# Reordering the steps of a software pipeline: attention with an FP4 feed-forward block on one core

### What is the reference?

```
x = x + xattn(ctx, layernorm(x), bias, seq_len)     # softmax((Q K^T) / sqrt(8) + b + mask) V
x = x + ffn(layernorm(x), w_gate, w_up, w_down)

def fp4_quant_dequant(x):                            # along the last dim, blocks of 16
    scale = maximum(max(abs(xb)) / 6.0, 1e-12)
    xn = xb / scale
    return GRID[searchsorted(MID, abs(xn))] * sign(xn) * scale

gate = fp4_linear(x, w_gate)
y = fp4_linear(x, w_up)
return fp4_linear(silu(gate) * y, w_down)
```

### Which lines change?

On VectorE the ln1 stats move ahead of `x_all`, and the ln1 aggregation behind the block maxima (`G_AMAX`); `o_inv` stands between `G_SCALE` and `G_INV`, `o_norm` behind `G_INV`, and the second maximum behind both. On TensorE the two transposes of `o_cols` move from behind the turn of q to ahead of the second product group. On ScalarE the copies into `v_pad` move from the end of the step to ahead of `gq_t`, and the copy of `k_rows` ahead of the tanh. The 60 filler products ahead of the first step go, and the 20 in each of steps -1 to 1 become 50, in five places; step -2 gets 20.

```diff
--- before.py
+++ after.py
@@ -420,6 +420,13 @@
                     wait(act, pv_done, n + 1)
                     wait(act, o_turned, n)
                     copy(o_cols[:, :], o_ps[:, 0, :]).then_inc(o_kept, 1)
+                n = t
+                if here(n):
+
+                    wait(act, pv_done, n - 1)
+                    v = kv_all[:, n, U:2 * U].rearrange("p (i e c d) -> p i e c d", e=2, c=CH, d=DH)
+                    copy(v_places(n % 2)[:, :, 0, :, 0:DH], v[:, :, 0])
+                    copy(v_places(n % 2)[:, :, 1, :, 16:16 + DH], v[:, :, 1]).then_inc(v_laid, 1)
                 if t == 2:
 
                     act.wait_ge(w_turned, 2)
@@ -451,18 +458,18 @@
 
                     wait(act, grid_vec[G_SCALED], n + 1)
                     nc.scalar.activation(g_abs[:, :], g_scaled[:, :], ACT.Abs, scale=ROUND_FACTOR).then_inc(grid_abs, 1)
+                n = t + 2
+                if here(n):
+
+                    wait(act, k_turned, n + 1)
+                    wait(act, st_done[1], n - 2)
+                    copy(k_rows[:, n % 3], rows_ps[:, :, :]).then_inc(k_kept, 1)
                 n = t - 3
                 if here(n):
 
                     wait(act, gate_done, n + 1)
                     wait(act, ffn_vec[F_GATE], n)
                     nc.scalar.activation(th[:, :], gate_ps[:, 0:I], ACT.Tanh, scale=0.5).then_inc(tanh_done, 1)
-                n = t + 2
-                if here(n):
-
-                    wait(act, k_turned, n + 1)
-                    wait(act, st_done[1], n - 2)
-                    copy(k_rows[:, n % 3], rows_ps[:, :, :]).then_inc(k_kept, 1)
                 if t == 0:
 
                     act.wait_ge(w_vec[G_SCALED], 1)
@@ -481,13 +488,6 @@
                     if n == 0:
                         act.wait_ge(mask_vec, 8)
                     copy(k_split[:, n % 2, :, 3, 0:2], bm_parts[:, n, :].bitcast(F32).unsqueeze(1).broadcast_to((P, H, 2))).then_inc(k_bias, 1)
-                n = t
-                if here(n):
-
-                    wait(act, pv_done, n - 1)
-                    v = kv_all[:, n, U:2 * U].rearrange("p (i e c d) -> p i e c d", e=2, c=CH, d=DH)
-                    copy(v_places(n % 2)[:, :, 0, :, 0:DH], v[:, :, 0])
-                    copy(v_places(n % 2)[:, :, 1, :, 16:16 + DH], v[:, :, 1]).then_inc(v_laid, 1)
 
             run_steps(act, step)
 
@@ -584,12 +584,6 @@
                     wait(dve, down_done, n - 1)
                     wait(dve, grid_vec[G_SCALED], n + H_LAG)
                     nc.vector.scalar_tensor_tensor(g_in[:, U:G], gated[:, :], 0.5, up_ps[:, 0:I], ALU.mult, ALU.mult).then_inc(ffn_vec[F_H], 1)
-                n = t - 6
-                if here(n):
-
-                    wait(dve, down_done, n + 1)
-                    wait(dve, up_done, upto(n + H_LAG + 1))
-                    nc.vector.tensor_tensor(x_all[:, n, :], down_ps, x_all[:, n, :], ALU.add).then_inc(out_vec, 1)
                 n = t + 4
                 if here(n):
 
@@ -597,6 +591,27 @@
                         dve.wait_ge(x_loaded[FIRST_OF[n]], 16)
                     wait(dve, ln1_vec[LN_AGGR], n)
                     nc.vector.bn_stats(ln1_stats[:, :], x_all[:, n, :]).then_inc(ln1_vec[LN_STATS], 1)
+                n = t - 6
+                if here(n):
+
+                    wait(dve, down_done, n + 1)
+                    wait(dve, up_done, upto(n + H_LAG + 1))
+                    nc.vector.tensor_tensor(x_all[:, n, :], down_ps, x_all[:, n, :], ALU.add).then_inc(out_vec, 1)
+                if t == -2:
+                    dve.wait_ge(w_loaded, 16 * 5)
+                    w_step(G_AMAX, G_SCALE, G_INV)
+                n = t - 2
+                if in_grid(n):
+
+                    if here(n):
+                        wait(dve, xn_act, n + 1)
+                    if here(n - H_LAG):
+                        wait(dve, ffn_vec[F_H], n - H_LAG + 1)
+                    wait(dve, grid_vec[G_SCALED], n)
+                    grid(n, G_AMAX)
+                n = t + 4
+                if here(n):
+
                     if n == 0:
                         dve.wait_ge(pool_const, CONSTANTS)
                     wait(dve, ln1_vec[LN_STATS], n + 1)
@@ -604,31 +619,23 @@
                     nc.vector.bn_aggr(ln_mv[:, LN1, :], ln1_stats[:, :]).then_inc(ln1_vec[LN_AGGR], 1)
                 if t == -4:
                     masks()
-                if t == -2:
-                    dve.wait_ge(w_loaded, 16 * 5)
-                    w_step(G_AMAX, G_SCALE, G_INV)
                 n = t - 2
                 if in_grid(n):
 
-                    if here(n):
-                        wait(dve, xn_act, n + 1)
-                    if here(n - H_LAG):
-                        wait(dve, ffn_vec[F_H], n - H_LAG + 1)
-                    wait(dve, grid_vec[G_SCALED], n)
-                    grid(n, G_AMAX)
                     grid(n, G_SCALE)
-                    grid(n, G_INV)
-                n = t + 1
-                if here(n):
-
-                    wait(dve, scores_done[1], n + 1)
-                    nc.vector.tensor_reduce(neg_max[:, HC:H], scores, AX_X, ALU.max, negate=True).then_inc(max_vec[MAX1], 1)
                 n = t - 1
                 if here(n):
 
                     wait(dve, o_turned, n + 1)
                     wait(dve, res_vec[O_NORM], n)
                     nc.vector.reciprocal(o_inv[:, :].rearrange("p (m c) -> p m c", c=CH), o_heads[:, :, :, DH]).then_inc(res_vec[O_SUM], 1)
+                n = t - 2
+                if in_grid(n):
+
+                    grid(n, G_INV)
+                n = t - 1
+                if here(n):
+
                     wait(dve, res_vec[O_SUM], n + 1)
                     wait(dve, res_vec[O_RES], n)
                     nc.vector.tensor_tensor(o_norm[:, :].rearrange("p (m c d) -> p m c d", c=CH, d=DH), o_heads[:, :, :, 0:DH],
@@ -637,12 +644,20 @@
                 n = t + 1
                 if here(n):
 
+                    wait(dve, scores_done[1], n + 1)
+                    nc.vector.tensor_reduce(neg_max[:, HC:H], scores, AX_X, ALU.max, negate=True).then_inc(max_vec[MAX1], 1)
+                n = t + 1
+                if here(n):
+
                     wait(dve, max_vec[MAX1], n + 1)
                     nc.vector.tensor_copy(part(n % 3, 0), nm).then_inc(max_vec[NM_H], 1)
+                if t == -1:
+                    w_step(G_SCALED)
+                n = t + 1
+                if here(n):
+
                     wait(dve, max_vec[NM_H], n + 1)
                     nc.vector.tensor_tensor(part(n % 3, 1), nm, part(n % 3, 0).bitcast(F32), ALU.subtract).then_inc(max_vec[NM_L], 1)
-                if t == -1:
-                    w_step(G_SCALED)
                 n = t - 2
                 if in_grid(n):
                     grid(n, G_SHIFTED)
@@ -723,12 +741,16 @@
                     wait(pe, qm_kept, m + 1)
                     wait(pe, exp_done[0], m + 1)
                 scores_and_turned(n, m, 0)
+                if -1 <= t < 2:
+                    keep_busy(10)
                 n = t
                 if here(n):
 
                     wait(pe, max_vec[NM_L], n + 1)
                     wait(pe, k_kept, upto(n + 2))
                     turn(q_split[:, n % 3], qm_turned)
+                if -1 <= t < 2:
+                    keep_busy(10)
                 n = t - 6
                 if here(n):
 
@@ -764,6 +786,13 @@
                     for c in range(1 + IC):
                         last = nc.tensor.transpose(gq_ps[:, c * P:(c + 1) * P], gq[:, c * P:(c + 1) * P], ident_f[:, :])
                     last.then_inc(gq_turned, 1)
+                n = t - 1
+                if here(n):
+
+                    wait(pe, o_kept, n + 1)
+                    for c in range(CH):
+                        last = nc.tensor.transpose(o_ps[:, 1, c * P:(c + 1) * P], o_cols[:, c * P:(c + 1) * P], ident_f[:, :])
+                    last.then_inc(o_turned, 1)
                 n, m = t + 1, t
                 if here(n):
 
@@ -779,13 +810,8 @@
                     wait(pe, qm_kept, n - 1)
                     wait(pe, k_kept, n)
                     turn(q_split[:, n % 3], q_turned)
-                n = t - 1
-                if here(n):
-
-                    wait(pe, o_kept, n + 1)
-                    for c in range(CH):
-                        last = nc.tensor.transpose(o_ps[:, 1, c * P:(c + 1) * P], o_cols[:, c * P:(c + 1) * P], ident_f[:, :])
-                    last.then_inc(o_turned, 1)
+                if -2 <= t < 2:
+                    keep_busy(10)
                 n = t - 3
                 if here(n):
 
@@ -804,10 +830,9 @@
                     wait(pe, ffn_vec[F_H], n)
                     wait(pe, out_vec, n - H_LAG)
                     nc.tensor.matmul(up_ps[:, 0:I], gq_t[:, 0, :], w_up_t[:, 0:I], start=True, stop=True).then_inc(up_done, 1)
-                if -1 <= t < 2:
-                    keep_busy(20)
-
-            keep_busy(60)
+                if -2 <= t < 2:
+                    keep_busy(10)
+
```

(18 more changed lines are left out.)

### What does the profiler show before the change?

One profiled execution on the slowest core, in us unless ns is written; L12 is line 12 of the kernel. 1 busy time (PEld: TensorE's weight loads), 2 busy tenths in 40 slices (PEclk: granted clock), 3 DMA queues, 4 the chain that ended last, 5 costly groups with the idle time before them and its releaser, 6 DMA issues.

```text
span 296.9 us, 8924 instructions
## 1 busy us (share of the span) xinstructions
PE 244.0 (82%) x3081; PEld 182.5 (61%) x3081; DVE 251.3 (85%) x610; ACT 227.8 (77%) x490; POOL 183.1 (62%) x368
## 2 busy tenths in 40 slices
PE   5577678889999998999999999999999999874843
PEld 5466556556666666666666666666666666653532
DVE  5454857999999999999999999999999999867560
ACT  2325688999999999999999999999999998662320
POOL 5723547666666677776666766666666675565321
PEclk9857997999999999999999999999999999999775
DMA  5994000000000000000000000000000000000000
GB/s 132 321 333 140 3 1 2 2 0 2 21 3 19 2 19 4 12 9 4 20 2 19 2 21 2 18 3 22 2 18 2 20 2 20 2 18 20 2 18 18
DMA packets 11580, 9.51 MB, mean 32 GB/s; under 512 B 720, under 2 KB 10768, under 8 KB 11536
## 3 DMA queue, kind: packets, MB, share of 16 engines
q1 hardware_dynamic: 11536, 8.95, 10.1%
HBM read 6.85 MB, written 2.10 MB: 30 GB/s over the span
## 4 chain that ended last, share of the span: by engine, by line
DVE 40%; issue 34%; PE 10%; POOL 9%; ACT 3%; DMA 1%; DVEq 1%; POOLq 1%; SPq 0%; ACTq 0%
DVE neg_max L578 7%; DVE g_inv L536 6%; DVE gated L668 4%; PE s_ps L689 3%; DVE o_norm L634 3%; DVE o_inv L631 3%; DVE ln_stats L654 2%; DVE g_inv L543 2%; POOL gq L319 2%; DVE q_split L643 2%; DVE x_all L592 2%; POOL ln_pow L362 2%; PE rows_ps L679 2%; DVE g_scale L541 2%; DVE ln_stats L599 2%
## 5 line engine op out<-in xcount | busy, mean ns | idle before, releaser
L689 PEld LDWEIGHTS s_ps<-k_rows,q_rows 26*128 26x128 f32 x512 | 34.7, 191 | 28.3 <-ACT k_rows L381 19.5
L689 PE MATMUL s_ps<-k_rows,q_rows 26*128 26x128 f32 x512 | 43.8, 289 | 6.8 <-DVE neg_max L578 2.9
L334 POOL TENSOR_TENSOR g_scaled<-g_in,g_inv 128x480 f32<-128x480 f32 x34 | 34.2, 1006 | 21.3 <-DVE g_inv L543 21.3
L578 DVE TENSOR_REDUCE neg_max<-s_ps 128x8 f32<-128x1024 f32 x32 | 39.0, 1218 | 6.3 <-PE s_ps L689 6.3
L625 DVE TENSOR_REDUCE neg_max<-s_ps 128x8 f32<-128x1024 f32 x32 | 39.1, 1221 | 5.3 <-PE s_ps L689 5.3
L679 PE MATMUL rows_ps<-ident_f,q_split 128*128 128x128 f32 x256 | 42.8, 291 | 0.2 <-DVE q_split L643 0.2
L693 PE MATMUL st_ps<-qm_rows,k_rows 28*128 28x128 f32 x512 | 42.5, 283 | 0.0
L381 ACT ACTIVATE gq_t<-gate_ps 128x512 f32<-128x512 f32 x34 | 20.3, 598 | 26.8 <-PE gate_ps L765 26.8
L358 POOL TENSOR_TENSOR ln_var<-ln_mv,eps 128x2 f32<-128x2 f32 x37 | 15.5, 419 | 38.4 <-DVE ln_mv L657 37.2
L765 PE MATMUL gate_ps<-ident_f,gq 128*128 128x128 f32 x136 | 23.4, 297 | 18.7 <-POOL gq L319 18.7
L319 POOL TENSOR_TENSOR gq<-g_grid,g_scale 128x480 f32<-128x480 bf16 x34 | 34.1, 1004 | 6.3 <-DVE g_grid L551 6.3
(11 more groups left out here) (93 smaller groups left out, 598.4 us busy)
## 6 DMA issues: line engine op xcount, KB each, us to landing
kv_all<-in_ctx_dram SPq DMA_DIRECT2D x1, 3072.0 KB, 20.4
out_dram<-x_all SPq DMA_DIRECT2D x16, 128.0 KB, 1.8
kv_all<-in_ctx_dram SPq DMA_DIRECT2D x1, 768.0 KB, 6.4
x_all<-in_x_dram SPq DMA_DIRECT2D x1, 384.0 KB, 4.6
kv_all<-in_ctx_dram SPq DMA_DIRECT2D x1, 256.0 KB, 3.6
w_raw<-in_L_ffn_w_down_dram SPq DMA_DIRECT2D x1, 176.0 KB, 3.8
x_all<-in_x_dram SPq DMA_DIRECT2D x1, 128.0 KB, 2.1
w_raw<-in_L_ffn_w_gate_dram SPq DMA_DIRECT2D x1, 128.0 KB, 3.4
```

The lines of the kernel that those rows point to most:

```text
L334: nc.gpsimd.tensor_tensor(blocks(g_scaled[:, :]), blocks(g_in[:, :]), each_block(g_inv[:, :]), ALU.mult).then_inc(grid_vec[G_SCALED], 1)
L578: nc.vector.tensor_reduce(neg_max[:, 0:HC], scores, AX_X, ALU.max, negate=True).then_inc(max_vec[MAX0], 1)
L689: last_s = nc.tensor.matmul(s_ps[:, e, i, :], q_rows[at, n % 2, i, :], k_rows[at, n % 3, i, :], start=True, stop=True)
```

### What were the times without the change?

| what | value |
|---|---|
| time, median of 3 runs | 299.77 us (298.85 to 300.45) |
| the profiled execution's own time | 298.73 us |
| its span | 296.9 us |
| VectorE (DVE) busy | 251.3 us, 85% |
| TensorE (PE) busy | 244.0 us, 82% |
| ScalarE (ACT) busy | 227.8 us, 77% |
| GpSimd (POOL) busy | 183.1 us, 62% |
| stretch 60 to 150 us: DVE, PE, ACT, POOL busy | 87.43, 80.68, 82.10, 62.55 us |
| granted TensorE clock, 0 to 37 / 37 to 60 / 60 to 265 us | 0.82 / 0.93 / 1.00 |
| start of the second maximum (line 625) in two steps | 149.09 and 156.62 us, so one step is 7.53 us |

### What happened to the run time?

Change in run time: +1.5%.

The kernel after takes 304.4 us (median of 4 runs, 303.95 to 305.8), the kernel before 299.4 us: a ratio of 1.0153, 95% interval 1.0119 to 1.0187. The change makes the kernel slower by 1.5%. Now and then a run falls into a slower state; medians and ratios here leave out two of 19 runs and one of 13 of the kernel before (304.82 to 305.09 us) and one of four of the kernel in which only the o transposes moved (346.39 us).

The account below looks back on a forecast made before the run. The prediction took VectorE to bound the middle, with two cross-engine loops nearly as long keeping the step at 7.5 to 7.6 us; with 0.5 us gained from fillers it forecast 299.3 us, 80% range 293.5 to 303 us.

Parts of the forecast that it names:

- The kernel is bound by VectorE where it works back to back: Middle steps: VectorE's nearly gapless operations last 7.53 us a step, with TensorE and ScalarE idle under a microsecond.
- VectorE's sum falls to about 7.2 us: VectorE's own work per step: falls from 7.53 us, net three times about 0.12 us, by separating dependent operations.
- The four parted pairs: On VectorE: stats and aggr, amax and scale, scale and inverse, o_inv and o_norm; the change separates these dependent neighbours.
- Two loops across engines hold the step at 7.5 to 7.6 us: Middle steps: cross-engine loops of about 7.5 and 7.55 us keep VectorE's expected 11 us gain from appearing.
- The second of them: Transposes delay second products and probs by about 0.2 us; through q_rows, g_abs, g_shifted to gq, about 7.55 us.
- the 0.18 us from g_abs's end to g_shifted's start: Between ScalarE's g_abs and VectorE's g_shifted: g_abs ended only 0.18 us ahead in the kernel before.
- The first loop, by way of o_inv: From gq's turn and o transposes through o_inv, g_inv, o_norm, maximum, g_shifted, stats and GpSimd to gq: about 7.5 us.
- The v copies fit in ScalarE's idle time ahead of gq_t: On ScalarE: the moved v copies fit in its idle 0.52 us ahead of gq_t.
- The filler products gain 0.5 us: TensorE fillers: act only in the first 37 us, at a granted clock of 0.82, and gain 0.5 us.

### Why was the prediction wrong?

**The main cause.** The two transposes of the attention output now stand between the turn of gq and the second product group, and that place lies on loops across the engines that set the length of the step. Moved alone, with nothing else changed, they lengthened the step from 7.53 to 7.75 us, by the 0.22 us that they take on TensorE, and the kernel to 1.0376 of its time. The rest of the change wins 0.13 us of it back, and what is left is a step of 7.62 us. As the traces read, this is because o_inv and o_norm no longer stand between the second maximum and g_shifted; that was not tested by itself. The longer step makes 2.1 us over the 25 full steps and 0.5 us in the first steps of the drain. With the o moves taken out of the kernel after and all else kept (and the old fillers), it took 300.81 us, against 304.87 us with them and 300.44 us for the kernel before.

**"The kernel is bound by VectorE where it works back to back": this step failed.** VectorE's records touch each other in the kernel before, but a loop through TensorE held the step. With one TensorE transpose left out of the kernel before, the step fell from 7.53 to 7.46 us, and to 7.41 or 7.42 us in steps in which VectorE has an operation less. So VectorE's string of operations was 7.46 us, close behind, and the loop from gq over its turn, the second product group, the second maximum, g_shifted, the statistics and the layer norm back to gq was 7.53 us. The prediction did not count this loop among those that hold the step.

**VectorE's sum falls to about 7.2 us: mis-sized.** In the step of the kernel after it is 7.62 - 0.25 = 7.37 us at most; the second maximum starts 0.04 us after the last product that it reads (152.81), so a part of that may be a wait. The four parted pairs do start closer (aggr 0.08 us ahead of amax's end), but g_scale grew from 0.18 to 0.42 us, since it now runs together with GpSimd's q_split and ends 0.04 us after it. The Trainium skill, "SBUF — State Buffer", "Who interferes with whom", has a pair of ports that VectorE and GpSimd share, "and it's an exclusive lock". The trace agrees: 0.42 us together with GpSimd's operation, 0.18 us without. Nor would a smaller sum have helped: with only two of these partings kept (statistics and aggregation, amax and scale) and the o part as before, the step stayed at 7.53 us.

**Two loops across engines hold the step at 7.5 to 7.6 us: the mechanism was right, the size was off.** The second of them (o transposes, second products, probs, q_rows, g_abs, g_shifted, statistics, GpSimd's layer norm, gq) is what the kernel after waits on. VectorE waits ahead of g_shifted for g_abs in 33 steps, 15.7 us in all. I added it up to about 7.55 us; it is 7.62. I took the 0.18 us from g_abs's end to g_shifted's start as room, but g_shifted starts 0.03 us after g_abs even where it waits for it, so the room was 0.15 us; and the transposes push by 0.22 us and not 0.2. That gives 7.53 - 0.15 + 0.22 = 7.60 us. I then put the time at 299.3 us as if 7.55 against 7.53 were nothing. The 0.09 us a step make 2.1 us over the 25 full steps, and the first steps of the drain, 7.15 us each for three, make 0.5 us more than before (21.45 against 20.94 us). With one transpose of gq left out of the kernel after, the step fell to 7.52 us and the time to 301.87 us, so a loop over this leg of TensorE does set it. VectorE's work does not: in the steps of the kernel after in which VectorE has an operation less, the step stays at 7.62 us and VectorE idles 0.35 us ahead of o_inv instead. The first loop, by way of o_inv, shows no idle time ahead of o_inv in the full steps.

**"The v copies fit in ScalarE's idle time ahead of gq_t": right.** They end at 151.92, gq_t starts at 152.03.

**The filler products gain 0.5 us: wrong, they gained nothing, and the profiled execution lost 2.7 us in the first steps.** The fillers alone changed nothing (1.0009, 0.9972 to 1.0046). That the new order costs the 2.7 us is not shown: up to the maximum of sequence 6 the kernel before took 62.80 us and the kernel after 65.49, but the kernel with the o part put back, whose step is 7.53 us, took 65.93. What goes with such a start is the granted clock of TensorE. From the maximum of sequence 3 to that of sequence 5 the kernel after took 18.77 us (39.11 to 57.88), the one before with the same fillers 16.46 us (38.64 to 55.10). Busy times in three windows, columns PE, PEld, DVE, ACT, POOL, granted clock, DMA share, GB/s; first the kernel after, then the kernel before with the new fillers:

```profile
44.00:48.00 4.00, 2.17 (x28) 1.72 (x24) 3.43 (x8) 3.03 (x6) 2.36 (x5) 0.85 0.00 2
48.00:52.00 4.00, 3.88 (x46) 2.88 (x45) 2.30 (x5) 2.98 (x7) 2.85 (x6) 0.50 0.00 0
52.00:56.00 4.00, 3.44 (x31) 2.51 (x30) 2.29 (x7) 2.66 (x5) 1.83 (x3) 0.80 0.00 0
```

```profile
44.00:48.00 4.00, 2.04 (x26) 1.36 (x24) 3.90 (x10) 3.60 (x9) 1.55 (x3) 1.00 0.01 2
48.00:52.00 4.00, 3.45 (x60) 2.67 (x60) 3.00 (x7) 3.44 (x8) 3.67 (x8) 1.00 0.02 4
52.00:56.00 4.00, 3.01 (x36) 1.88 (x39) 3.90 (x11) 3.92 (x10) 1.87 (x5) 1.00 0.00 0
```

The second of these windows in the kernel with the o part put back, and then in the kernel before:

```profile
48.00:52.00 4.00, 3.44 (x48) 2.63 (x48) 2.12 (x6) 2.96 (x8) 3.72 (x8) 0.50 0.00 0
48.00:52.00 4.00, 4.00 (x60) 3.18 (x52) 2.37 (x6) 2.92 (x6) 3.35 (x6) 0.75 0.00 0
```

At 0.50, the lower of the clock's two levels (1.2 GHz), the products that weigh the values took 1.94 us instead of 1.08 in one step of the kernel after. One step of the kernel before shows the same 1.94 us, in an execution that reached the maximum of sequence 6 at 62.80 us, so this one step is not the whole loss. An idea of what the lower clock is worth comes from ten runs of the kernel after with one transpose less: the two with the highest mean granted clock (0.969) took 299.91 and 300.24 us, the other eight (0.945 to 0.960) 301.77 to 302.57 us, about 1.7 us more. Of the ten runs of the kernel before with the new fillers only the two with the lowest clock (0.940 and 0.947) took longer, 303.49 and 302.99 us against 299.50 to 300.53. So the new order may bring the fall more often; why the clock fell is open, and how much of the 2.7 us is the clock was not told apart.

The last steps added 1.3 us, of which 0.5 is told above. Of the rest, 0.75 us is one step (7.08 instead of 6.33 us). It took 7.08 us as well in the kernel before with only new fillers and in the kernel with old fillers and the o part put back, so neither the fillers nor the o moves are needed for it. The granted clock in that step was 0.84 where it took 6.33 us and 0.70 to 0.75 where it took 7.08.

**The range** reached to 303 us, and the kernel took 304.4; the range took in the loop but neither the first steps nor the drain, and leaned to the fast side by a gain on VectorE that no loop let through.

### What carries over to other kernels?

In a software pipeline over several engines, an engine whose records touch each other need not be what sets the step. Add up every loop that leads from an operation back to itself one step later, across all engines and all ways; when two lie within 0.1 us of each other, time taken off one comes back only down to the other, and an operation put into the longest comes back in full. Before moving an operation ahead in an engine's order, look at what it pushes back: here two transposes that VectorE needed soon were put ahead of products that VectorE and ScalarE waited for. And read the first steps from more than one execution: here they differed by 3 us between kernels with the same step.

### What did the runs show of the hardware?

A record may hold a wait. The second maximum, 128x1024 out of PSUM, was recorded with 1.22 us where it started 0.05 us after the last product that it reads and with 1.16 us where it started 0.16 us after it, and the view of the waits showed no idle time for either in the middle steps. The length alone proves no wait: the first maximum, of the same size, was recorded with 1.22 us about 0.5 us after its products had ended.

Small VectorE operations between SBUF tiles stretch to GpSimd's end. The low part of the maxima (128x16) took 0.19 us at 18.34 us of the kernel before, where GpSimd was idle, 0.46 us in its middle and 0.34 us in the kernel after. In the middle it ends 0.04 us after GpSimd's `x_all` (before: 158.91 against 158.87; after: 154.66 against 154.62). GPSIMD Engine Reference, "Key points", in the Trainium skill names VectorE instructions "with two SBUF inputs" as those that contend, and this one has two; the trace agrees. So, as an estimate, about 0.27 us (0.46 - 0.19) of VectorE's 7.46 us string in the kernel before was GpSimd's.
